# Writing out two counted loops: attention steps and pairs of expert tiles as straight code

### Which function is being tuned?

```python
x1 = layernorm(layernorm(x)) ; x2 = layernorm(ctx)        # x: 32 x 112 x 256, ctx: 32 x 375 x 192
q, k, v = x1 @ Wq + bq, x2 @ Wk + bk, x2 @ Wv + bv
attn = softmax(q @ k.T * scale)                           # one head, per batch element
x = x + (attn @ v) @ Wo + bo

h = layernorm(x)                                          # 3584 rows of 256
scores = sigmoid(h @ gate_w.T + lb_bias)                  # 8 experts
topw, topi = top_k(scores, 2); topw = topw / (topw.sum(-1) + 1e-8)
for e in range(8):                                        # silu-gated experts, 128 units each
    wmean = mean of topw over the rows that chose e
    out += where(e in topi, mlp_e(h) * wmean, 0)
x = x + out + shared_mlp(h)                               # 256 units
```

### What was edited?

Both helpers become one Python loop with `r` = 0 throughout. Every step then takes the branch of `need` and `reach` for numbers: constant waits, constant addresses, no `passed`. The order of the work on each engine, its buffers and its counts stay.

```diff
@@ def steps(eng, step, first=-5)
-                for i in range(first, LEAD):
-                    step(i, 0)
-                with eng.Fori(0, TURNS) as r:
-                    for i in range(LEAD, LEAD + GROUP):
-                        step(i, r)
-                for i in range(LEAD + GROUP * TURNS, LAST):
+                for i in range(first, LAST):
                     step(i, 0)
@@ def tiles(eng, step)
-                first = 6
-                turns = (PAIRS - 2 - first) // 4
-                for i in range(first):
-                    step(i, 0)
-                with eng.Fori(0, turns) as r:
-                    for i in range(first, first + 4):
-                        step(i, r)
-                for i in range(first + 4 * turns, PAIRS + DEPTH):
+                for i in range(PAIRS + DEPTH):
                     step(i, 0)
```

### What did one profiled run look like?

One profiled execution on the slowest core, in us unless ns is written; L12 is line 12 of the kernel. 1 busy time (PEld: TensorE's weight loads), 2 busy tenths in 40 slices (PEclk: granted clock), 3 DMA queues, 4 the chain that ended last, 5 costly groups with the idle time before them and its releaser, 6 DMA issues. The chain is left out here.

```text
span 533.6 us, 10870 instructions
## 1 busy us (share of the span) xinstructions
PE 410.4 (77%) x2626; PEld 355.1 (67%) x2627; DVE 278.9 (52%) x1084; ACT 218.3 (41%) x500; POOL 253.6 (48%) x292
## 2 busy tenths in 40 slices
PE   2878999998887979798719925788888888877762
PEld 2756778776676768676508824677777777766652
DVE  1526666665566666556608748443343344424552
ACT  0246676654454555444314231244443444432210
POOL 1436775445556575566630730044454444453343
PEclk9989999999798999979658967998898899879886
DMA  7963342223224333322341213044334444228884
GB/s 200 236 200 119 103 136 66 63 79 107 72 90 124 96 88 101 91 62 85 115 142 49 88 53 80 20 121 135 113 113 132 118 123 121 80 66 211 242 223 121
DMA packets 48006, 61.17 MB, mean 115 GB/s; under 512 B 6782, under 2 KB 38849, under 8 KB 47842
## 3 DMA queue, kind: packets, MB, share of 16 engines
q1 hardware_dynamic: 40338, 45.24, 31.4%
q0 software_dynamic: 6144, 14.75, 8.4%
q10 hardware_dynamic: 1488, 0.75, 0.5%
HBM read 34.37 MB, written 20.51 MB: 103 GB/s over the span
## 5 line engine op out<-in xcount | busy, mean ns | idle before, releaser
L1048 POOL DMA_INDIRECT expert_rows<-returned,row_to x64 | 62.5, 976 | 100.7 <-ACT returned L1116 62.6
L462 POOL TENSOR_SCALAR ctx_norm<-ctx_raw,rstd,minus_mean_rstd 125x192 f32<-125x192 f32 x96 | 47.3, 505 | 57.1 <-issue 22.2
L96 POOL DMA_INDIRECT token_rows<-send,send_rows x56 | 55.9, 999 | 35.2 <-DVE send_rows L236 20.1
L456 POOL TENSOR_TENSOR rstd<-var_eps,minus_half 128x5 f32<-128x5 f32 x39 | 46.3, 1187 | 42.2 <-DVE var_eps L530 41.3
L740 PE MATMUL s_ps<-ctx_norm_t,q_t 97*112 97x375 f32 x128 | 50.5, 520 | 2.2 <-ACT probs L645 1.2
L622 ACT ACTIVATE ctx_norm_t<-x2t_ps 97x750 f32<-97x750 f32 x32 | 25.5, 797 | 48.3 <-PE x2t_ps L750 37.6
L792 PE MATMUL ct_ps<-probs_t,ctx_norm 125*97 125x112 f32 x384 | 42.8, 261 | 0.0
L1432 PE MATMUL g_ps<-gate_up_hi,tile_t_hi 128*128 x128 | 41.2, 322 | 1.3 <-DVE tile_t_lo L1195 1.3
L792 PEld LDWEIGHTS ct_ps<-probs_t,ctx_norm 125*97 125x97 f32 x384 | 39.6, 166 | 0.1
L1195 DVE TENSOR_TENSOR tile_t_lo<-d_ps,tile_t_hi 128x512 fp32r<-128x512 f32 x32 | 22.1, 692 | 33.3 <-ACT tile_t_hi L1098 23.1
L1432 PE MATMUL g_ps<-gate_up_hi,tile_t_lo 128*128 x128 | 38.3, 299 | 0.0
(11 more groups left out here) (204 smaller groups left out, 1157.1 us busy)
## 6 DMA issues: line engine op xcount, KB each, us to landing
ctx_raw<-in_ctx_in SPq DMA_DIRECT2D x32, 281.2 KB
returned<-token_rows SPq DMA_DIRECT2D x64, 129.0 KB
returned<-expert_rows SPq DMA_DIRECT2D x16, 448.0 KB, 6.6
out<-x_sb SPq DMA_DIRECT2D x8, 448.0 KB, 3.4
x_sb<-in_x SPq DMA_DIRECT2D x1, 3136.0 KB, 26.3
x_norm_all<-x_norm SPq DMA_DIRECT2D x28, 112.0 KB
send<-x_norm_all SPq DMA_DIRECT2D x28, 112.0 KB
stage<-in_gate_up_t SPq DMA_DIRECT2D x8, 320.0 KB, 3.4
```

The source lines that it names most:

```text
L96: nc.gpsimd.indirect_dma_start(token_rows, bass.IndirectOffsetOnAxis(ap=slots[:, j, k:k + 1], axis=0), rows[0:T, j, :], None, bounds_check ...
L456: nc.gpsimd.tensor_tensor(RS[:, j, :], VE[:, j, :], HALF[:, :], ALU.pow).then_inc(rstd_ready, 1)
L462: nc.gpsimd.tensor_scalar(X2N[:, (i + 3) % 4, t, 0:DC], RAW[:, (i + 3) % 4, t, :], RS[0:KP, j, t:t + 1], NM[0:KP, j, t:t + 1], ALU.mult, A ...
L1048: nc.gpsimd.indirect_dma_start(expert_rows, bass.IndirectOffsetOnAxis(ap=DEST[:, p % 4, k:k + 1], axis=0), YO[:, p % 2, k, :], None, bound ...
```

### How fast was the old version?

| what | time |
|---|---|
| median of 3 timed runs | 503.64 us (501.54 to 503.99) |
| the profiled execution: its span, first to last instruction | 533.6 us |
| time of the profiled execution beyond its span | not given |
| TensorE busy in the span | 410.4 us (77%) |
| VectorE, GpSimd, ScalarE busy | 278.9, 253.6, 218.3 us |
| loop over attention steps | 132 to 224 us of the span |
| loop over pairs of tiles | 354 to 457 us |

### Faster or slower?

The kernel now needs 1.3% less time.

With both loops written out the kernel takes 495.8 us (median of four runs, 495.22 to 497.11), against 503.3 us for the kernel before on the same chip: 0.9865 of it, 95% interval 0.982 to 0.991. The forecast was 493.1.

A forecast was written before the change was run, and what follows sets the result against it. TensorE was taken as the fullest engine, held by x_norm waits in the attention and by its sequencer in the pairs. Attention 3.3 plus pairs 7.2 gave 10.5 us, so 503.64 - 10.5 = 493.1 us, range 484 to 501.5.

The forecast's parts named there:

- What bounds the kernel, and the comparison with straight code beside the loop: Both loops: TensorE is fullest; already written-out steps beside each loop show the price of the loop's form.
- The chain of x_norm: Attention loop, from GpSimd's rstd through VectorE and ScalarE to TensorE: 2.62 us falls to 2.09, taken as 0.54 a turn.
- Pairs, 7.2 us: Loop over pairs: a step falls from 3.36 us by 0.30, for 24 pairs 7.2 us; bounds nothing to 9.7.
- late updates: Loop over pairs: "remote" updates stretch steps to 4.4 to 6.4 us; taken as part of the profile's 30 us excess.
- The first bound: Pairs, TensorE's sequencer: 30 register instructions of 32 ns and six branches of 215 ns, 2.3 us by their own durations.
- Attention, 3.3 us: Attention loop: two chains save 0.54 and 0.57 us in each of three turns, 3.3 us; bounds 1.6 and 8.8.
- the logits: Attention loop, from VectorE's x_sb to TensorE's q_ps: 9.40 us falls to 8.83, 0.57 less a turn.
- Attention, all else, and SyncE: Other attention register waits of GpSimd, ScalarE and SyncE, and SyncE's tile loads: costed at nothing.
- Only the attention gains: Rival: a chain through TensorE, ScalarE and VectorE paces the pairs; 500.3 us; 0.18, shared with half the pairs' gain.
- Nothing changes: Rival for the whole kernel: without the profiler register instructions may pass beside the engines; about 503 us, chance 0.10.
- More than forecast: Rival: late updates lose their grip, the clock stays up, or branches' code fetches are saved; 477.1 to 487.6 us, chance 0.15.
- Late code: Rival: straight code needs nine more instruction packets, arriving in the loop over pairs and holding TensorE; up to 507.5 us, chance 0.07.

The follow-up runs named there:

- the second profile: The unchanged kernel before profiled once more, no edit: the profiled execution took 502.65 us with a span of 500.9.
- turns of twelve: Against the kernel before: pairs written out on all engines but TensorE, whose pair loop has two turns of twelve steps, not six of four; 502.45 us, ratio 0.9998.
- sends apart: Changed kernel with block slot j=1 sent one step later, so two indirect DMAs, not four, precede that rstd: 484.6 us; with attention looped again, 487.2 us.

### Why was the prediction right or wrong?

*What bounds the kernel, and the comparison with straight code beside the loop.* Right. The chain of x_norm came out at the 2.09 us of the earlier trace rows.

*Pairs, 7.2 us.* Right in its mechanism, and somewhat high: 6.0 (4.7 to 7.3) with all engines, 7.7 (6.4 to 9.0) with TensorE alone, and 5.2 us in the traces of the 24 steps (79.49 to 74.29). The straight step was 3.10 us, between the 3.01 and 3.11 forecast; the looped one was 3.31, not 3.36. The steps that gave 3.36 (the trace has twelve, not eleven, and the stretched ones begin at 4.0 us) were picked from the execution with the late updates, where four stretches of the lower clock fell among them; the second profile has none there. The reason stood in the text as well, that TensorE's sequencer sets the pace. The first bound, 30 register instructions and six branches by their own durations (2.3 us), was the wrong kind of price: by their distance of 0.1 us, 58 instructions come to the 5.5 us, though which of them carry it is not shown.

*Attention, 3.3 us.* Here the sum was mis-sized: 1.3 us (0.05 to 2.6) was measured. Both links were there, 0.53 us for the x_norm chain and 0.38 in place of 0.57 for the logits, 2.7 us in three turns. The step that failed is "I expect the low clock to stay and keep 3.3": the clock stayed low, but not for the same time. It took 3.4 or 6.8 us a turn, and the changed kernel got the longer form three times. The text had named a sign close to this as one that would prove it wrong, "an attention turn in which the time saved comes back at the next wait"; it came back in the clock and not at a wait. The sign for right, turns of 29.5 us, was met in the kernel with only the attention written out (29.57, in two of its three turns) and not in the changed one (30.8). That the total still fell within the range is in part the width of that range: 6.8 us were measured where the sum had 10.5.

*Attention, all else, and SyncE.* Costed at nothing; with all engines but TensorE written out the pairs gave 1.0006, so that holds there. For the attention no run tests it by itself.

*The late updates.* "I take those late updates to be part of that difference" is now shown: a second profile spans 500.9 us without them, 32.7 us less, of which 20.3 lie in the 24 looped steps. So it was right to take the terms from undisturbed stretches.

*The rivals.* Only the attention gains: refuted, it was the other way round. Nothing changes: outside the interval. More than forecast: the clock took time and gave none, and the branches' code gave nothing. The rule of the Trainium skill, Runtime: NRT & Kernel Launch, "Instruction fetch mechanics", is for targets outside the prefetched window; the prediction applied it to each back branch without showing that a turn's start lies outside. In the looped stretch of the second profile one packet came, and with turns of twelve four came in the first turn and none in the second, so in loops of this length no branch back fetched its code again. Late code: seven packets instead of one, no idle time at them, and by the estimate above under 1 us in all.

### What carries over to other kernels?

Where an engine looks full but its sequencer issues many small instructions between the engine's own, count them: here each wait added cost 0.1 us in the loop and in straight code alike, and dropping 123 implied ones gave 5.7 us, almost as much as writing the loop out. In such a case write out the loop on that engine alone. And where a wait is followed by a lower clock, shorten the wait until the clock stays up before counting any gain beside it; the two sends moved by one step gave 11 us, more than the whole change.

### What did the runs show of the hardware that was not expected?

- A matmul engine that the profile shows as busy in 99% of a stretch was still paced by its instruction stream: 96 waits fewer in 24 steps took the median step from 3.07 to 2.89 us.
- The lower clock came in stretches of 3.4 or 6.8 us beside the same wait of 2.7 to 3.4 us. In the eleven profiles with all four sends ahead of rstd it came 43 times at these waits: 22 stretches began before the wait had ended, and all lasted 6.8 us; 21 began behind it, and all but one lasted 3.4. What decides when one begins stays open. Behind a wait of 0.70 us it did not come; behind waits of 1.1 us it came twice in the kernel with looped attention and sends apart (at 135.0 and 220.3 us, 3.4 us each), but not behind two of 1.3 us between them.
- The attention ended 14.3 us earlier with the sends apart (230.11 against 244.38 us, the last row maximum), and the profile's span became 13.0 us shorter, the median 11.2: a little was given back behind it, where 30.7 us at the lower clock follow in both. That stretch, and waits of 12.1 and 8.1 us behind it, are what is left to take; it wasn't tried.
